# Two norms of a channel stage: one `pow` of eight columns a tile, or four columns a tile and eight for every second tile

## The chip, the cores and the metric

The kernel runs on one core of a Trainium2 chip. The metric is the device time of one launch in microseconds (us), median of several executions. TensorE (PE), VectorE (DVE), ScalarE (ACT), GpSimd (POOL) and SyncE (SP, which here only issues DMAs) run their own instruction streams and meet at semaphores.

## The reference, cut to what matters

An input of 32 images, 128 channels, 64x64 pixels goes through two layers. The change touches the first half of the second layer alone:

```python
# --- layer 1 ---
x = x + blur(_ln_c(x))            # norm over the 128 channels, eps 1e-6, then a 4x4 depthwise blur
t = tokens(x)
logits = _ln_t(t) @ gate_w.T      # norm over the same 128 channels, eps 1e-5
probs  = softmax(logits, axis=tokens); the 8 largest of each (image, expert) are kept
# _ln: (v - mean) / sqrt(var + eps)
```

So each pixel needs two inverse roots: one of the variance before the blur (the *first norm*, called `c` in the kernel), one of the variance after the blur is added (the *second norm*, called `t`). Both are computed as `(var + eps) ** -0.5` on POOL.

## The kernel before, in words

The whole kernel has five stages, one after the other. The change is in the third, the channel stage (`sync_c`, `tensor_c`, `scalar_c`, `gpsimd_c`, `vector_c`), which works from 3103 to about 4597 us of the profiled execution.

**Tiles and steps.** The 32 images are 16 pairs; a pair is 16 tiles of 128 channels x 512 pixels, the two images in turn. All engines run the same list of steps `c`, each engine doing in step `c` its part of several tiles: the helper `pipeline` writes the first 16 steps (and the last ones) out and runs the rest in a loop of 32 steps, two pairs an iteration. So once in two pairs, at the beginning of a step with `c % 16 == 0`, every engine goes through the loop's edge. I call `c % 16` the *position*, and 16 positions a *round*; what is done once a pair (below) always falls on the same position.

**What each engine does in step `c`, in this order.**

- DVE (`step` in `vector_c`): moments of the second norm for tile c-2 (`token_moments`: four `bn_stats` L1208 from PSUM, then four `bn_aggr` L1217 into `mom[..., 4:8]`), moments of the first norm for tile c+4 (the same into `mom[..., 0:4]`), the addition of the blurred tile c (L1278), and at even `c` the gate logits of tiles c-6 and c-5 (L1308, which needs the second norm's roots spread over rows, `rows_c`). Once a pair: at positions 9, 13, 1 and 5 a maximum of a quarter (L1294), at 6 the places of the eight largest (L1234), at 8 their marking (L1240), at 9 to 12 the four masks of the probabilities (L1248), at 10 a small scaling (L1255), at 13 the weighted sum of the chosen rows (L1260 to L1270).
- POOL (`step` in `gpsimd_c`): waits for both moments; `var_sum` = variances + eps for eight columns, four of tile c+4 and four of tile c-2 (L1135); `minus_c` (L1137); `root` = `pow` of all eight (L1143); `shift_c` = minus mean times root (L1148); then `x_ring` += `y_ring` for tile c+6 (L1160). At position 8 it also issues eight gathers (L1170), at position 12 it takes eight roots of the chosen rows (L1175, L1177).
- ACT: `tokens` copy of tile c-2 (L1091), four scalings of tile c+4 into `blur_in` by `shift_c` and `root` (L1099), copy of the moments of tile c-2 (L1105).
- PE: gates of tiles c-6, c-5 at even c (L1031), transposes of tile c-2 (L1039) and of tile c+4 (L1020, which needs POOL's addition and ACT's `blur_in` of step c-2), blur matmuls of tile c (L1058).
- SP: store of tokens c-3 (L958), store of tile c (L965), **at odd c** the store of the second norm's roots of two tiles to DRAM (L971), **at even c** their load spread over rows (L982, after the store of the step before has landed), then the load of tile c+8 (L927), at positions 0 to 7 the loads of `y_ring` (L935), at position 14 the store of a pair's probabilities, 2 MB (L1002). SP issues them strictly in this order, all on one DMA queue.

**Where DVE may run ahead of POOL.** `mom` has two places for each norm. `token_moments` waits, ahead of its `bn_aggr`, until POOL has read the place: at step c for `var_ready` of step c-2, for either norm. (`var_ready` counts L1135, one a step.)

Of the kernel before, what the change touches and what calls it, by code (L numbers as in the profile page):

```python
# [21 lines left out]
ALU = mybir.AluOpType  # L22
# [29 lines left out]
def metaformer(nc, x, herm_w, ffn_w, ffn_v, gamma, beta, blur, gate_w, gate_b, w1, w2, out, scratch):  # L52
# [19 lines left out]
    with ctx:  # L72
# [216 lines left out]
        var_sum = sb("var_sum", [P, 2, 2 * SUB], scope=scope_c)  # L289
        root = sb("root", [P, 4, 2 * SUB], scope=scope_c)  # L290
# [41 lines left out]
        root_ready = sem("root_ready")  # L332
        shift_c_ready = sem("shift_c_ready")
# [94 lines left out]
        outputs_loaded = sem("outputs_loaded")  # L428
        outputs_ready, OUTPUTS_BASE = gap_step, 2 * STREAMS + 3
        chosen_ready = sem("chosen_ready")  # L430
# [479 lines left out]
        def sync_c(sp):  # L910
# [39 lines left out]
            def step(r, c, has):  # L950
# [120 lines left out]
        def scalar_c(act):  # L1071
            def step(r, c, has):
# [20 lines left out]
                if has(4):  # L1093
# [3 lines left out]
                    for j in range(SUB):  # L1097
                        at = slice(j * P, (j + 1) * P)
                        ins = act.activation(blur_in[:, n % 8, at], p_x2[n % 2][:, at], ACT.Identity,  # L1099
                                             bias=shift_c[:, n % 2, j:j + 1], scale=root[:, c % 4, j:j + 1])  # L1100
# [11 lines left out]
        def gpsimd_c(pool):  # L1112
# [8 lines left out]
            for tile, part, value in ((both_eps, slice(0, SUB), 1e-6), (both_eps, slice(SUB, 2 * SUB), 1e-5),  # L1121
                                      (eps_t8, slice(0, 8), 1e-5), (half8, slice(0, 8), -0.5)):
                pool.memset(tile[:, part], value).then_inc(diag_step, 1)
            pool.wait_ge(diag_step, 8)

            def step(r, c, has):
                if has(-2) or has(4):

                    k = c % 2
                    lo, hi = (0 if has(4) else SUB), (2 * SUB if has(-2) else SUB)  # L1130
                    if has(-2):
                        wait_c(pool, mom_t_ready, r, c - 2)
                    if has(4):
                        wait_c(pool, mom_c_ready, r, c + 4)
                    pool.tensor_tensor(var_sum[:, k, lo:hi], mom[:, k, lo:hi, 1], both_eps[:, lo:hi], ALU.add).then_inc(var_ready, 1)  # L1135
                    if has(4):
                        pool.tensor_tensor(minus_c[:, k, :], mom[:, k, 0:SUB, 0], minus_one[:], ALU.mult).then_inc(minus_ready, 1)  # L1137
                    if has(0) and (not isinstance(r, int) or c >= 0):
                        alone(pool, blur_in_ready, 2 * PT * r + c + 1)
                    if not isinstance(r, int) or c >= 6:  # L1140
                        alone(pool, root_stored, 16 * (PT * r + (c - 4) // 2))
                    wait_c(pool, var_ready, r, c + 4)
                    pool.tensor_tensor(root[:, c % 4, lo:hi], var_sum[:, k, lo:hi], half8[:, lo:hi], ALU.pow).then_inc(root_ready, 1)  # L1143
                    if has(4):
                        wait_c(pool, root_ready, r, c + 4)
                        wait_c(pool, minus_ready, r, c + 4)
                        wait_c(pool, blur_in_ready, r, c + 2)
                        pool.tensor_tensor(shift_c[:, k, :], minus_c[:, k, :], root[:, c % 4, 0:SUB], ALU.mult)\  # L1148
                            .then_inc(shift_c_ready, 1)
# [31 lines left out]
        def vector_c(dve):  # L1181
# [23 lines left out]
            def token_moments(r, n, given, src, parts, parts_done, first, ready, used, back):  # L1205
# [4 lines left out]
                for s, ahead, per in used:  # L1210
                    wait_c(dve, s, r, n - back + ahead, per=per)
# [63 lines left out]
            def step(r, c, has):  # L1275
# [183 lines left out]
        def tensor_e(pe):  # L1459
            def step(r, c):  # L1460
                q = RING * r + c
                pe.wait_ge(chosen_ready, q + 1)
# [19 lines left out]
        def vector_e(dve):  # L1482
            dve.wait_ge(outputs_loaded, 64)
# [81 lines left out]
```

## Time and profile before

| what | value |
|---|---|
| median of three runs | 5171.03 us (5169.97 to 5182.0) |
| profiled execution: time | 5181.77 us |
| profiled execution: span, first to last instruction | 5179.8 us |
| busy share of the span: PE, DVE, POOL, ACT | 84%, 79%, 40%, 30% |
| channel stage | 3103 to 4597 us, 16 pairs |

The span is what the rows below are read from; it is 2 us shorter than the execution's own time, and 9 us longer than the median. Busy times leave out waits, semaphores and the issue of DMAs. "Idle before" is the time an engine stood still ahead of an instruction, with the one that ended it.

### The profile page before, as it was taken

To read this page: it belongs to the slowest core of one execution; us is meant where nothing else is said; L and a number is where in the kernel's file an instruction comes from. 1 tells how busy PE (TensorE), PEld (TensorE's weight loads), DVE (VectorE), ACT (ScalarE), POOL (GpSimd) and SP (SyncE) were. 2 spreads that over 40 slices of the span, in tenths; PEclk is the share of its full clock that TensorE was granted. 3 is DMA by queue.
4 is the path that set the end of the run, shared out by engine and by line. 5 is a ranking of instruction groups with operands and counts; after the bars stand their busy time and mean duration, and the time that the engine had idled before them with its cause. 6 is when DMAs were issued, how large, how long until landed. Compare 5 with 4: busy or idle time off the path is not lost. (4 is left out here: it accounts for less than half of the span.)

```text
span 5179.8 us, 76282 instructions
## 1 busy us (share of the span) xinstructions
PE 4354.1 (84%) x15697; PEld 2395.6 (46%) x15697; DVE 4095.7 (79%) x12864; ACT 1536.5 (30%) x3499; POOL 2078.2 (40%) x2514
## 2 busy tenths in 40 slices
PE   8999999999999999999969848776777777744777
PEld 4444444444444444444434316555555555522333
DVE  8999999999999999999968647788888888851444
ACT  2222222222222222222217634443344443410000
POOL 3333333333333333333310008777677777730000
PEclk9999999999999999999989869888898898967666
DMA  2333333333333333333349997677676776749999
GB/s 75 110 108 95 109 94 108 94 108 106 96 111 91 111 91 112 100 102 109 93 170 376 399 343 243 223 238 222 218 246 218 231 246 206 245 169 352 368 413 369
DMA packets 497466, 973.14 MB, mean 188 GB/s; under 512 B 111216, under 2 KB 113712, under 8 KB 484848
## 3 DMA queue, kind: packets, MB, share of 16 engines
q1 hardware_dynamic: 492528, 960.58, 55.9%
q0 software_dynamic: 4608, 9.58, 0.8%
q14 instruction: 296, 2.42, 0.2%
q8 instruction: 34, 0.56, 0.0%
HBM read 530.62 MB, written 439.35 MB: 187 GB/s over the span
## 5 line engine op out<-in xcount | busy, mean ns | idle before, releaser
L545 PE MATMUL psum<-basis,herm 128*128 128x512 f32 x4608 | 2146.2, 593 | 0.0
L545 PEld LDWEIGHTS psum<-basis,herm 128*128 128x128 f32 x4608 | 819.5, 191 | 737.6 <-issue 671.4
L701 DVE SCALAR_TENSOR_TENSOR basis<-z,basis 128x512 f32<-128x512 f32 x1792 | 1127.1, 675 | 0.0
L596 ACT ACTIVATE z<-psum 128x512 f32<-128x512 f32 x256 | 152.9, 597 | 1936.1 <-PE psum L531 1936.1
L624 POOL TENSOR_TENSOR rstd<-var_eps,minus_half 128x4 f32<-128x4 f32 x512 | 680.3, 1329 | 40.2
L622 POOL TENSOR_TENSOR var_eps<-moments,eps_t 128x4 f32<-128x4 f32 x256 | 141.2, 551 | 1338.5 <-DVE moments L679 902.8
L1058 PE MATMUL psum<-band,blur_in 128*128 128x320 f32 (+4 forms) x2944 | 674.9, 384 | 0.0
L1099 ACT ACTIVATE blur_in<-psum,shift_c,root 128x128 f32<-128x128 f32 x1024 | 385.7, 457 | 768.2 <-POOL shift_c L1148 761.1
L1058 PEld LDWEIGHTS psum<-band,blur_in 128*128 128x128 f32 x2944 | 550.6, 212 | 115.9 <-issue 25.2
L674 DVE BATCH_NORM_STATS2 sub_stats<-psum 128x6 f32<-128x128 f32 x2048 | 450.8, 280 | 2.9 <-PE psum L562 1.7
L1143 POOL TENSOR_TENSOR root<-var_sum,half 128x8 f32<-128x8 f32 (+1 forms) x262 | 424.8, 1621 | 0.7
L1020 PE MATMUL psum<-ident,x_ring 128*128 128x128 f32 x1024 | 183.8, 309 | 279.8 <-ACT blur_in L1099 230.2
L1471 PE MATMUL psum<-prob_in,chosen 64*128 64x512 f32 x512 | 296.9, 862 | 144.7 <-DMA x_in<-x_dram 82.0
L1160 POOL TENSOR_TENSOR x_ring<-x_ring,y_ring 128x512 f32<-128x512 f32 x256 | 391.6, 1530 | 59.0 <-DMA x_ring<-x_dram 40.0
L587 ACT ACTIVATE z_tm<-psum,shift,rstd 128x128 f32<-128x128 f32 x1024 | 381.6, 451 | 18.3 <-DVE shift L687 17.2
L821 PE MATMUL psum<-chunk,v_t 128*128 128x512 f32 x624 | 290.5, 626 | 69.6 <-ACT chunk L883 35.4
L1501 DVE TENSOR_TENSOR x_in<-psum,x_in 128x512 f32<-128x512 f32 x256 | 168.4, 687 | 215.5 <-PE psum L1471 214.0
L844 DVE SCALAR_TENSOR_TENSOR chunk<-chunk,norm_a,psum 128x512 f32<-128x512 f32 x316 | 234.7, 746 | 118.9 <-DMA chunk<-wx_dram 45.7
L697 DVE TENSOR_TENSOR basis<-psum,basis 128x512 f32<-128x512 f32 x256 | 176.7, 690 | 128.4 <-ACT basis L598 128.4
L1020 PEld LDWEIGHTS psum<-ident,x_ring 128*128 128x128 f32 x1024 | 132.4, 159 | 302.5 <-POOL x_ring L1160 278.1
L1471 PEld LDWEIGHTS psum<-prob_in,chosen 64*128 64x128 f32 x512 | 125.5, 273 | 314.8 <-issue 298.4
L622 POOL TENSOR_TENSOR var_eps<-moments,eps_c 128x4 f32<-128x4 f32 x256 | 141.2, 552 | 320.1 <-DVE moments L679 320.1
(138 smaller groups left out, 5261.1 us busy)
## 6 DMA issues: line engine op xcount, KB each, us to landing
chunk<-wx_dram SPq DMA_DIRECT2D x40, 2048.0 KB, 19.7
token_dram<-tokens SPq DMA_DIRECT2D x256, 260.0 KB, 5.0
x_in<-in_x_dram SPq DMA_DIRECT2D x256, 256.0 KB, 3.0
x_dram<-x SPq DMA_DIRECT2D x256, 256.0 KB, 2.0
rstd_rows<-rstd_dram SPq DMA_DIRECT2D x256, 256.0 KB, 3.3
wx_dram<-wx SPq DMA_DIRECT2D x32, 2048.0 KB, 6.6
y_dram<-chunk SPq DMA_DIRECT2D x32, 2048.0 KB, 18.7
x_ring<-x_dram SPq DMA_DIRECT2D x256, 256.0 KB, 4.1
```

What stands on the lines that cost most here:

```text
L545: mm = pe.matmul(p_conv[c % 2][:], herm[:, k, :], basis[:, c % 2, k, :], start=(k == 0), stop=(k == DEG))
L587: ins = act.activation(dst[:, at], src[:, at], func, bias=bias[:, j:j + 1], scale=scale[:, j:j + 1])
L624: pool.tensor_tensor(result, added_eps[:, k, :], minus_half[:], ALU.pow).then_inc(ready, 1)
L674: ins = dve.bn_stats(parts[:, k, j, :], src[:, j * P:(j + 1) * P])
L701: dve.scalar_tensor_tensor(basis[:, k, d, :], z2[:, k, :], float(CENTRE[d]), basis[:, k, d - 2, :], ALU.subtract, ALU.mult).then_inc(basis ...
L821: pe.matmul(banks[k], v_t[:], before, start=True, stop=True).then_inc(product_done[k], 1)
L1020: mm = pe.transpose(bank[:, j * P:(j + 1) * P], src[:, j * P:(j + 1) * P], ident[:])
L1058: mm = pe.matmul(p_blur[c % 2][:, lo - first:hi - first], blur_in[:, n % 8, s % SUB * P:(s % SUB + 1) * P], band_cols[:, lo - s * P + P:hi ...
L1099: ins = act.activation(blur_in[:, n % 8, at], p_x2[n % 2][:, at], ACT.Identity, bias=shift_c[:, n % 2, j:j + 1], scale=root[:, c % 4, j:j ...
L1143: pool.tensor_tensor(root[:, c % 4, lo:hi], var_sum[:, k, lo:hi], half8[:, lo:hi], ALU.pow).then_inc(root_ready, 1)
L1160: pool.tensor_tensor(x_rows, x_rows, y_rows, ALU.add).then_inc(x2_ready, 1)
L1471: pe.matmul(banks[t][:], chosen[half, c, :], prob_in[half, c, t * TOK:(t + 1) * TOK], start=True, stop=True).then_inc(spread, 1)
```

## The change

The eight columns of `var_sum` and `root` are parted into tiles of their own for the first norm (`var_c`, `root_c`, four columns) and the second (`var_t`, `root_t`, four columns for each of two tiles). The first norm keeps its place in every step. The second norm's addition and `pow` leave it and are done at odd steps alone, for two tiles at once, between `shift_c` and the addition into `x_ring`. DVE's moments of the second norm now wait for `var_t_ready` (counted once in two steps) in place of `var_ready`; SP's store of the roots waits for `root_t_ready`. One memset of constants fewer; two semaphores of the last stage are shared with earlier ones with a base added, so that the two new ones fit. The rest of the kernel is the same.

```diff
@@ gpsimd_c, step
-                if has(-2) or has(4):
+                if has(4):
                     k = c % 2
-                    lo, hi = (0 if has(4) else SUB), (2 * SUB if has(-2) else SUB)
-                    if has(-2):
-                        wait_c(pool, mom_t_ready, r, c - 2)
-                    if has(4):
-                        wait_c(pool, mom_c_ready, r, c + 4)
-                    pool.tensor_tensor(var_sum[:, k, lo:hi], mom[:, k, lo:hi, 1], both_eps[:, lo:hi], ALU.add).then_inc(var_ready, 1)
...
+                    wait_c(pool, mom_c_ready, r, c + 4)
+                    pool.tensor_tensor(var_c[:, k, :], mom[:, k, 0:SUB, 1], eps_c[:], ALU.add).then_inc(var_ready, 1)
+                    pool.tensor_tensor(minus_c[:, k, :], mom[:, k, 0:SUB, 0], minus_one[:], ALU.mult).then_inc(minus_ready, 1)
+                    wait_c(pool, blur_in_ready, r, c + 2)
                     wait_c(pool, var_ready, r, c + 4)
-                    pool.tensor_tensor(root[:, c % 4, lo:hi], var_sum[:, k, lo:hi], half8[:, lo:hi], ALU.pow).then_inc(root_ready, 1)
...
+                    pool.tensor_tensor(root_c[:, c % 4, :], var_c[:, k, :], minus_half[:], ALU.pow).then_inc(root_ready, 1)
+                    wait_c(pool, root_ready, r, c + 4)
+                    wait_c(pool, minus_ready, r, c + 4)
+                    pool.tensor_tensor(shift_c[:, k, :], minus_c[:, k, :], root_c[:, c % 4, :], ALU.mult).then_inc(shift_c_ready, 1)
+                if has(-3) and c % 2 == 1:
+                    n = c - 3
+                    wait_c(pool, mom_t_ready, r, n + 1)
+                    wait(pool, root_t_ready, r, n // 2 - 1, unroll=PT)
+                    pool.sem_inc(passed, 1)
+                    pool.tensor_tensor(var_t[:], mom[:, :, SUB:2 * SUB, 1], both_eps[:].rearrange("p (k s) -> p k s", k=2), ALU.add)\
+                        .then_inc(var_t_ready, 1)
+                    if not isinstance(r, int) or n >= 4:
+                        alone(pool, root_stored, 16 * (PT * r + n // 2 - 1))
+                    wait(pool, var_t_ready, r, n // 2, unroll=PT)
+                    pool.tensor_tensor(root_t[:, n % 4:n % 4 + 2, :], var_t[:], half8[:].rearrange("p (k s) -> p k s", k=2), ALU.pow)\
+                        .then_inc(root_t_ready, 1)
@@ vector_c, token_moments
                 for s, ahead, per in used:
-                    wait_c(dve, s, r, n - back + ahead, per=per)
+                    if s is var_t_ready:
+                        wait(dve, s, r, n // 2 - 1, unroll=PT)
+                    else:
+                        wait_c(dve, s, r, n - back + ahead, per=per)
@@ vector_c, step
                     token_moments(r, c - 2, x3_turned, p_x3[c % 2], parts_t, parts_t_done, SUB, mom_t_ready,
-                                  ((tokens_ready, 0, 2), (var_ready, 6, 1)), 2)
+                                  ((tokens_ready, 0, 2), (var_t_ready, 0, 1)), 2)
@@ sync_c, step, odd c
-                    wait_c(sp, root_ready, r, n + 7)
+                    wait(sp, root_t_ready, r, n // 2, unroll=PT)
                     sp.sem_inc(passed, 1)
                     sp.dma_start(root_dram[n // 2 % 2, :, :].rearrange("i (p s) -> p i s", p=P),
-                                 root[:, (n + 2) % 4:(n + 2) % 4 + 2, SUB:2 * SUB]).then_inc(root_stored, 16)
+                                 root_t[:, n % 4:n % 4 + 2, :]).then_inc(root_stored, 16)
```

## Rows read from the trace of the kernel before

**Rows 1.** Page, part 1: busy us (share of the span) and instructions of each engine.
```profile
PE 4354.1 (84%) x15697; PEld 2395.6 (46%) x15697; DVE 4095.7 (79%) x12864; ACT 1536.5 (30%) x3499; POOL 2078.2 (40%) x2514
```

**Rows 2.** Stretches: us; busy PE, PEld, DVE, ACT, POOL; clock, DMA share, GB/s.
```profile
3601.20:3696.00 94.80, 71.26 (x345) 53.88 (x345) 78.53 (x315) 38.21 (x103) 68.39 (x92) 0.84 0.71 228
3649.00:3659.00 10.00, 9.81 (x57) 7.58 (x56) 9.10 (x43) 4.55 (x14) 9.40 (x14) 1.00 0.98 366
3659.00:3661.00 2.00, 1.97 (x14) 1.62 (x13) 1.71 (x14) 1.98 (x6) 1.56 (x2) 1.00 0.21 76
```

**Rows 3.** Waits of the channel stage: us in total, times, longest us.
```profile
ACT blur_in L1099 <- POOL shift_c L1148: 761.1, 254, 63.7
```

**Rows 4.** Groups by form, POOL, channel stage: busy us, mean ns of one.
```profile
L1143 POOL TENSOR_TENSOR root<-var_sum,half 128x8 f32<-128x8 f32 x250 | 412.6, 1650 | 0.2
L1143 POOL TENSOR_TENSOR root<-var_sum,half 128x4 f32<-128x4 f32 x12 | 12.2, 1014 | 0.5
```

**Rows 5.** Timeline, positions 7 to 11 of one round: start us, us, idle before.
```profile
3597.59 0.20 POOL L1135 TENSOR_TENSOR var_sum<-mom,both_eps 128x8 f32<-128x8 f32 x1 [5.98 <-DVE mom L1217]
...
3613.65 0.38 DVE L1217 BATCH_NORM_AGGREGATE mom<-parts_t 128x2 f32<-128x6 f32 x4
...
3614.90 0.22 POOL L1135 TENSOR_TENSOR var_sum<-mom,both_eps 128x8 f32<-128x8 f32 x1
...
3617.61 1.57 DVE L1255 TENSOR_SCALAR weight<-weight,exp_inv 128x8 f32<-128x8 f32 x1
...
3617.72 1.51 ACT L1099 ACTIVATE blur_in<-psum,shift_c,root 128x128 f32<-128x128 f32 x4 [8.54 <-POOL shift_c L1148]
...
3624.67 0.69 DVE L1278 TENSOR_TENSOR x_ring<-psum,x_ring 128x512 f32<-128x512 f32 x1 [2.75 <-PE psum L1058]
...
3625.08 1.54 POOL L1160 TENSOR_TENSOR x_ring<-x_ring,y_ring 128x512 f32<-128x512 f32 x1
...
3625.28 2.43 DVE L1248 SCALAR_TENSOR_TENSOR prob<-logits,prob 128x1024 f32<-128x1024 f32 x1
```

**Rows 6.** Timeline, POOL at position 12: an addition and a `pow` of eight columns.
```profile
3634.12 0.21 POOL L1175 TENSOR_TENSOR chosen_var<-chosen_rows,eps_t 128x8 f32<-128x8 f32 x1
...
3636.02 0.20 POOL L1135 TENSOR_TENSOR var_sum<-mom,both_eps 128x8 f32<-128x8 f32 x1
```

**Rows 7.** Timeline, another round, positions 10 and 11.
```profile
3898.33 0.38 DVE L1217 BATCH_NORM_AGGREGATE mom<-parts_t 128x2 f32<-128x6 f32 x4
...
3900.73 0.21 POOL L1135 TENSOR_TENSOR var_sum<-mom,both_eps 128x8 f32<-128x8 f32 x1
...
3904.91 0.38 DVE L1217 BATCH_NORM_AGGREGATE mom<-parts_t 128x2 f32<-128x6 f32 x4 [1.59 <-ACT tokens L1105]
...
3908.98 0.69 DVE L1278 TENSOR_TENSOR x_ring<-psum,x_ring 128x512 f32<-128x512 f32 x1 [1.77 <-PE psum L1058]
3909.59 1.22 DVE L1248 SCALAR_TENSOR_TENSOR prob<-logits,prob 128x1024 f32<-128x1024 f32 x1
```

**Rows 8.** Timeline, positions 14 to 2, no loop's edge between: SP's issues, DVE's wait.
```profile
3648.27 0.35 SPq L1002 DMA_DIRECT2D prob_dram<-prob  x1
...
3651.28 0.41 SPq L971 DMA_DIRECT2D root_dram<-root  x1
...
3659.04 1.11 SPq L982 DMA_DIRECT2D rows_c<-root_dram  x2
...
3663.05 0.69 DVE L1308 TENSOR_TENSOR logits<-psum,rows_c 128x512 f32<-128x512 f32 x1 [1.58 <-DMA rows_c<-root_dram]
```

**Rows 9.** Timeline, the same places where the loop's edge lies between.
```profile
3555.39 1.07 SPq L927 DMA_DIRECT2D x_ring<-x_dram  x1
...
3562.68 0.33 SPq L958 DMA_DIRECT2D token_dram<-tokens  x1
```

**Rows 10.** Timeline: a root of POOL (position 9), a mask of DVE (10).
```profile
3615.21 1.67 POOL L1143 TENSOR_TENSOR root<-var_sum,half 128x8 f32<-128x8 f32 x1
...
3616.42 1.22 DVE L1248 SCALAR_TENSOR_TENSOR prob<-logits,prob 128x1024 f32<-128x1024 f32 x1
```

More of the change, by code:

```diff
@@ L288, in metaformer @@
         mom = sb("mom", [P, 2, 2 * SUB, 2], scope=scope_c)
-        var_sum = sb("var_sum", [P, 2, 2 * SUB], scope=scope_c)
-        root = sb("root", [P, 4, 2 * SUB], scope=scope_c)
+        var_c = sb("var_c", [P, 2, SUB], scope=scope_c)
+        var_t = sb("var_t", [P, 2, SUB], scope=scope_c)
+        root_c = sb("root_c", [P, 4, SUB], scope=scope_c)
+        root_t = sb("root_t", [P, 4, SUB], scope=scope_c)
         minus_c = sb("minus_c", [P, 2, SUB], scope=scope_c)
@@ L332, in metaformer @@
         root_ready = sem("root_ready")
+        var_t_ready = sem("var_t_ready")
+        root_t_ready = sem("root_t_ready")
         shift_c_ready = sem("shift_c_ready")
@@ L426, in metaformer @@
         scope_e.close()
-        outputs_loaded = sem("outputs_loaded")
+        outputs_loaded, LOADED_BASE = c_loaded, 80
         outputs_ready, OUTPUTS_BASE = gap_step, 2 * STREAMS + 3
-        chosen_ready = sem("chosen_ready")
+        chosen_ready, CHOSEN_BASE = hid_t_ready, BUNCHES
         pair_loaded, PAIR_BASE = [slots[1] for slots in chunk_loaded], 16 * len(range(1, CHUNKS, RING_B))
@@ L1099, in step @@
                         ins = act.activation(blur_in[:, n % 8, at], p_x2[n % 2][:, at], ACT.Identity,
-                                             bias=shift_c[:, n % 2, j:j + 1], scale=root[:, c % 4, j:j + 1])
+                                             bias=shift_c[:, n % 2, j:j + 1], scale=root_c[:, c % 4, j:j + 1])
                     ins.then_inc(blur_in_ready, 1)
@@ L1119, in gpsimd_c @@
                                    pattern=[[-1, 4], [1, IMG_W]], channel_multiplier=-1).then_inc(diag_step, 1)
[L1121 to L1124, printed above, removed]
+            for tile, value in ((both_eps, 1e-5), (eps_t8, 1e-5), (half8, -0.5)):
+                pool.memset(tile[:], value).then_inc(diag_step, 1)
@@ L1126, in step @@
+            pool.wait_ge(diag_step, 7)
             def step(r, c, has):
-                if has(-2) or has(4):
+                if has(4):
                     k = c % 2
-                    lo, hi = (0 if has(4) else SUB), (2 * SUB if has(-2) else SUB)
-                    if has(-2):
-                        wait_c(pool, mom_t_ready, r, c - 2)
-                    if has(4):
-                        wait_c(pool, mom_c_ready, r, c + 4)
-                    pool.tensor_tensor(var_sum[:, k, lo:hi], mom[:, k, lo:hi, 1], both_eps[:, lo:hi], ALU.add).then_inc(var_ready, 1)
[L1136 to L1141, printed above, removed]
-                    wait_c(pool, var_ready, r, c + 4)
-                    pool.tensor_tensor(root[:, c % 4, lo:hi], var_sum[:, k, lo:hi], half8[:, lo:hi], ALU.pow).then_inc(root_ready, 1)
[L1144 to L1149, printed above, removed]
@@ L1461, in step @@
                 q = RING * r + c
-                pe.wait_ge(chosen_ready, q + 1)
+                pe.wait_ge(chosen_ready, q + 1 + CHOSEN_BASE)
                 pe.wait_ge(pair_loaded[c], 48 * r + 48 + PAIR_BASE)
```

2 lines of the change are left out of this document (1 added, 1 removed).

## The prediction

> **What bounds the kernel now.** I read the page's busy shares first: PE is busy 84% and DVE 79% of the launch, POOL 40% [rows 1]. That average is made by other stages. In the stretch that holds one round of the channel stage (94.8 us) DVE is busy 78.5 us, PE 71.3 and POOL 68.4 [rows 2]: no engine fills it, so the round is a chain that passes from one to another, and what counts is which wait ends last where. The list of waits puts ACT waiting for POOL's `shift_c` on top, 761 us in 254 waits [rows 3]. This is what the change goes for, and it misleads: ACT is idle most of the time and would wait for something in any case. So I followed one round in the timeline, always asking what released whom. It falls into three parts.
>
> Positions 7 to 11 are POOL's. The addition at position 7 starts when DVE's moments come (idle 5.98); from there POOL has no idle time except inside its eight gathers, until the addition at position 9, 17.31 us later. ACT waits 8.54 for that step's `shift_c`, PE waits for ACT, and DVE's addition of the blurred tile of position 11 waits 2.75 for PE [rows 5].
>
> From that addition on, through the masks and the weighted sum of position 13, to the moments of position 15, DVE runs almost without a gap: this part is DVE's.
>
> Positions 15 to 7 are the DMA queue's. SP issues the store of the roots of position 15, and can issue the load of them (L982) only when it has landed, 7.76 us later; the logits of position 2 then wait 1.58 for that load [rows 8]. SP's queue goes on so, one store, one landing, one load, every two steps up to the logits of position 6, whose search (L1234) releases the moments of position 7. In this part POOL is a step or more ahead of SP.
>
> **The change part by part.** A `pow` of eight columns takes 1.650 us, of four 1.014 [rows 4]: each step's first chain is 0.64 shorter. The second norm's pair of instructions costs POOL what the addition and `pow` of eight chosen columns cost now, 1.90 from the start of the first to the start of what follows [rows 6]. It stands at odd steps behind `shift_c` and before the addition into `x_ring`. POOL's work in a round thus grows by 8 x 1.90 - 16 x 0.64 = 5.0 us.
>
> *(a) Positions 7 to 9.* Up to `shift_c` of position 9 there are three shorter chains and one second-norm pair (that of position 7; position 9's own comes behind): 1.90 - 3 x 0.64 = -0.02. I take 0. The expected gain is eaten here, on the one stretch where POOL sets the pace.
>
> *(b) DVE's new wait at position 10.* Before, DVE could take the second norm's moments of an even step c once POOL had read those of c-2. Now it needs `var_t` of step c-1, which at position 9 lies behind the gathers. DVE did this aggregate at 3613.65 while POOL's position 9 began at 3614.90 [rows 5]. After the change position 9 begins 1.90 - 2 x 0.64 = 0.62 later, and `var_t` ends some 1.75 into it (two starts of 0.16, a root of 1.08 with its gap, `shift_c` 0.15, itself 0.2), so DVE stands until 3617.3, 3.6 us. Queued behind it are the first norm's moments, the addition, the logits and mask 10, and for them wait SP's store and PE's later gates. What hides it: `weight`, which took 1.57 beside POOL's addition, falls to about 0.2 as that addition is over by then, and there is the idle 2.75 before the addition of position 11 [rows 5]. 3.6 - 1.35 < 2.75: nothing is lost in a round like this. In the other kind of round DVE's aggregate came 2.40 before POOL's position 9, so it stands 4.8 us, plus some 0.4 as mask 10 then meets POOL's addition; idle time to absorb it is 1.59 + 1.77 plus 0.5 before the moments in between [rows 7]. 1.3 stays in the one shown. I laid this sum beside all rounds: of 14 whole rounds five are of the first kind (0 to 0.2), nine of the second (0.1 to 1.4). Together +10 us. Bounds: 0, if `var_t` comes early enough, and 14 x 1.4 = 20.
>
> *(c) Mask 11.* In the five rounds of the first kind mask 11 takes 2.43 since POOL's addition began 0.20 before it; in the others 1.22 [rows 5, 7]. Now POOL takes the first root then and its addition comes some 3 us later, so the mask runs at 1.22 and DVE, which sets the pace there, is 1.2 earlier: 5 x -1.2 = -6. Bounds: 0 and -6.
> The trace also shows that a root of POOL doesn't hold a mask: mask 10 starts 1.21 after a root that lasts 1.67 and still takes 1.22 [rows 10]. The Trainium skill (SBUF — State Buffer, "SBUF: two separate sides") has POOL and a DVE instruction with two SBUF inputs exclude each other for the whole instruction, whoever starts first. For the additions the trace agrees (2.43 against 1.22); for the roots it does not, and by that rule mask 11 would start only behind the new root, which I price among the rivals from rows.
>
> *(d) The root store of position 15.* `root_t` ends behind `root_c`, `shift_c` and `var_t`, some 3.5 us into its step in place of 2.0, and SP takes the store as soon as it may: it is issued 1.5 later, in each round, with everything that SP has queued behind it (the load of x, the stores of the next step). Does it land later? At 3648.27 the 2 MB of probabilities went out on the same queue, and the DMA engines are busy 0.98 of the stretch 3649 to 3659, then 0.21: the store issued at 3651.28 landed when that backlog was worked off [rows 2, 8]. Issued at 3652.8 it is still in the backlog. So where no loop's edge follows (8 rounds) I take 0.2 each, +2 (bounds 0 and 1.5 each).
> Behind this sentence alone stands a rule: the Trainium skill (DMA: Bandwidth & Descriptors, "Queues, rings and completion order") says that a DMA's completion increment lands only after every earlier write of that DMA engine; by it the landing is tied to the probabilities and not to the issue, and the trace's drop from 0.98 to 0.21 at the landing agrees.
> Where the edge follows (7 rounds), SP ends its step 15 at about 3556.46 and starts position 0 at 3562.68 [rows 9], by then the store has landed; what shifts is the start of the edge, +1.5, and part of it is spent under the same backlog: 0.7 each, +5 (bounds 0 and 1.5 each). POOL enters the edge 1.25 later too, with its next chain 0.64 shorter, and is then still ahead of SP.
>
> *(e) The later odd steps.* At positions 1, 3 and 5 the store waits for SP's own queue and not for POOL, whose roots were ready 4 us or more before in the round shown; +2 there costs nothing. If that cover went, each would cost what is over, up to 1. POOL's addition is up to 1.25 later at odd steps and PE's transposes of position 1, 3 and 7 with it; behind them is the wait of 1.58 for the row load [rows 8], which takes it up. The other DVE waits for `var_t` (positions 8, 12, 14, 0, 2) are met or cost under 1 us on DVE where it has slack before POOL's position 9. The memset and the shared semaphores: 0. At the end of the stage the last roots are eight columns and not four: +1.
>
> Sum: 0 + 10 - 6 + 2 + 5 + 1 = +12 us. Against the profiled execution's 5181.8 (span 5179.8 and 2.0 around it) this is 5193.8; the median of the three runs is 10.7 below that execution, so the median after should be 5183.
>
> **The rivals.**
> *The shorter chain gets through (faster).* Where POOL stands idle until DVE's moments come, its `shift_c` is 0.64 earlier: positions 7, 12, 14, 3, 5, 6. If each were on the path, 6 x 0.64 x 15 rounds = 58 less: 5113. For it: the 761 us of waits [rows 3]. Against: behind position 7 the gathers' stretch takes it back (a), behind 12 and 14 DVE has no gap, and from 15 on SP sets the pace.
> *The root store lands 1.5 later in each round (slower).* (d) at its upper bound, 15 x 1.5 = 22 in place of 7: +28, 5199. It decides if the landing follows the issue, that is if the backlog has passed before the store by the time it is issued. For it: later stores of the round land 5 to 6 us after their issue with no 2 MB ahead. Against: rows 2.
> *DVE's stall at position 10 is absorbed (no change).* -6 + 8 = +2: 5173. For it: up to 3.9 us of idle time ahead of the addition of position 11.
> *A root holds a mask.* Mask 11 then starts when the four-column root ends, 0.9 late, and the gain (c) is 0.3 a round: 5188. Against: rows 10.
> *POOL becomes the bound.* 15 x 5.0 = 75: 5246. Against: it is busy 68.4 of 94.8 [rows 2].
>
> **How the numbers follow.** Forecast 0.35, the store later 0.27, the stall absorbed 0.19, the shorter chain 0.09 (in whole or part), a root holds a mask 0.07, POOL the bound 0.03. A change of under 0.3%, 15.5 us, can't be told from none here. Faster is the shorter chain and a sliver of the absorbed stall: 0.10. Within 0.3% is up to 5186.5: the absorbed stall, about two thirds of the forecast, a little of the rest: 0.47. Slower: 0.43. The terms' own bounds give -6 + 0 at one end (5165) and 20 + 12 + 10.5 + 1 = 43 at the other (5214); I give 5158 to 5210, which reaches into the faster rival and leaves out 2 in 10.
>
> **What would show it.** In the profile after: `pow` groups of 128x4 x256 at 1.01 and of 128x8 x128 at 1.65; POOL's position 9 about 17.9 after position 7; DVE idle 3 to 5 us before the second norm's aggregate of position 10, released by POOL's `var_t`; mask 11 at 1.2 in nearly all rounds; SP's root store of position 15 about 4.5 after the 2 MB store, its rows' load still some 10 to 11 after that; waits for the row load at positions 2, 4 and 6 as before; a round 0.8 us longer on average. I am wrong if rounds shrink (then a place where POOL waits for DVE was on the path), or if the rows' load moves by the full 1.5 or the round by more than 2 us.

## The result, and the profile after

The kernel after takes 5203.8 us (median of four runs, 5202.6 to 5207.5), the kernel before 5171.3 (four runs, 5170.0 to 5182.0): a ratio of 1.0059, 95% interval 1.0046 to 1.0072. That is 32 us slower. The forecast was 12 slower, which could not have been told from no change: the time lies in the stated range (5158 to 5210), but the size was missed by 20 us, and the larger part of what was measured has a cause that the sum doesn't hold (below).

The page of the kernel after, busy us of each engine, against [rows 1]:

```profile
PE 4348.6 (84%) x15697; PEld 2395.6 (46%) x15697; DVE 4088.8 (79%) x12864; ACT 1534.9 (30%) x3499; POOL 2177.7 (42%) x2757
```

Only POOL has more to do, 99.5 us, in 243 more instructions. The working had 15 x 5.0 = 75. Its groups in the channel stage, by form (busy us, mean ns of one, idle before), against [rows 4]:

```profile
L1138 POOL TENSOR_TENSOR root_c<-var_c,minus_half 128x4 f32<-128x4 f32 x256 | 268.2, 1048 | 6.3 <-POOL minus_c L1135 6.3
L1153 POOL TENSOR_TENSOR root_t<-var_t,half 128x8 f32<-128x8 f32 x125 | 210.1, 1681 | 9.8
...
L1134 POOL TENSOR_TENSOR var_c<-mom,eps_c 128x4 f32<-128x4 f32 x256 | 66.5, 260 | 213.3 <-DVE mom L1225 212.8
L1141 POOL TENSOR_TENSOR shift_c<-minus_c,root_c 128x4 f32<-128x4 f32 x256 | 61.5, 240 | 20.1
```

The forms are the ones forecast. Unheld, the small ones take 0.20 and the root 1.02; the means of 0.26, 0.24 and 1.05 are some long ones among them, which the timeline shows below. One round in numbers (the stretch's us; busy PE, PEld, DVE, ACT, POOL; clock, DMA share, GB/s), and the 10 us from about the store of the probabilities on, and the 2 behind them, against [rows 2]:

```profile
3604.60:3700.40 95.80, 70.64 (x345) 53.70 (x345) 75.94 (x313) 38.12 (x101) 75.53 (x106) 0.86 0.70 228
3656.00:3666.00 10.00, 7.20 (x33) 5.62 (x33) 8.29 (x41) 4.19 (x13) 8.89 (x15) 0.84 0.99 369
3666.00:3668.00 2.00, 2.00 (x14) 1.15 (x11) 0.70 (x3) 1.43 (x5) 1.84 (x4) 0.95 0.17 42
```

POOL has 7.1 more than in the round of before, but still 20 us free, and the round is 1.0 longer. The waits of the channel stage (us in total, times, longest), against [rows 3]:

```profile
ACT blur_in L1103 <- POOL shift_c L1141: 778.7, 256, 63.8
...
PE psum L1024 <- POOL x_ring L1165: 312.0, 94, 12.7
POOL var_c L1134 <- DVE mom L1225: 212.8, 104, 6.8
...
DVE mom L1225 <- POOL var_t L1148: 83.9, 40, 4.6
...
PE psum L1024 <- ACT blur_in L1103: 9.0, 8, 3.5
```

The same view of the kernel before, its lines on PE's transposes (L1020 there, L1024 here), which the rows ahead of the prediction left out:

```profile
PE psum L1020 <- ACT blur_in L1099: 230.2, 79, 13.1
...
PE psum L1020 <- POOL x_ring L1160: 35.0, 24, 3.5
```

This is the finding. Before, PE's transposes waited for ACT, which waits for `shift_c`, in 79 waits; 24 ended with POOL's addition into `x_ring`. After, 94 waits and 312 us end with that addition, and 8 with ACT. The two lines together grew only from 265 to 321 us, so it is the releaser that changed, not so much the sum. The change made the first of POOL's two results earlier and the second later, and the transposes need both. The timeline of the kernel after shows where: positions 9 to 12 of the round that [rows 5] show of before (start us, us, idle before and its releaser), then SP's stores and the load of [rows 8], then the logits of position 2.

```profile
3623.07 0.22 POOL L1134 TENSOR_TENSOR var_c<-mom,eps_c 128x4 f32<-128x4 f32 x1
...
3623.44 1.04 POOL L1138 TENSOR_TENSOR root_c<-var_c,minus_half 128x4 f32<-128x4 f32 x1
3624.56 0.20 POOL L1141 TENSOR_TENSOR shift_c<-minus_c,root_c 128x4 f32<-128x4 f32 x1
3624.71 0.20 POOL L1148 TENSOR_TENSOR var_t<-mom,both_eps 128x8 f32<-128x8 f32 x1
3624.79 1.50 ACT L1103 ACTIVATE blur_in<-psum,shift_c,root_c 128x128 f32<-128x128 f32 x4 [7.27 <-POOL shift_c L1141]
3624.99 1.64 POOL L1153 TENSOR_TENSOR root_t<-var_t,half 128x8 f32<-128x8 f32 x1
3625.16 0.38 DVE L1225 BATCH_NORM_AGGREGATE mom<-parts_t 128x2 f32<-128x6 f32 x4 [3.37 <-POOL var_t L1148]
...
3626.59 1.51 POOL L1165 TENSOR_TENSOR x_ring<-x_ring,y_ring 128x512 f32<-128x512 f32 x1
...
3627.93 1.26 DVE L1256 SCALAR_TENSOR_TENSOR prob<-logits,prob 128x1024 f32<-128x1024 f32 x1
3628.07 1.18 POOL L1134 TENSOR_TENSOR var_c<-mom,eps_c 128x4 f32<-128x4 f32 x1
...
3628.16 1.12 PE L1024 MATMUL psum<-ident,x_ring 128*128 128x128 f32 x4 [8.00 <-POOL x_ring L1165]
...
3629.18 0.25 DVE L1263 TENSOR_SCALAR weight<-weight,exp_inv 128x8 f32<-128x8 f32 x1
...
3632.97 0.69 DVE L1286 TENSOR_TENSOR x_ring<-psum,x_ring 128x512 f32<-128x512 f32 x1 [0.94 <-PE psum L1062]
3633.58 1.22 DVE L1256 SCALAR_TENSOR_TENSOR prob<-logits,prob 128x1024 f32<-128x1024 f32 x1
3633.68 1.18 POOL L1141 TENSOR_TENSOR shift_c<-minus_c,root_c 128x4 f32<-128x4 f32 x1
...
3638.53 1.22 DVE L1256 SCALAR_TENSOR_TENSOR prob<-logits,prob 128x1024 f32<-128x1024 f32 x1
3638.54 2.09 POOL L1138 TENSOR_TENSOR root_c<-var_c,minus_half 128x4 f32<-128x4 f32 x1
...
3655.56 0.36 SPq L1006 DMA_DIRECT2D prob_dram<-prob  x1
...
3660.18 0.37 SPq L975 DMA_DIRECT2D root_dram<-root_t  x1
...
3666.51 1.11 SPq L986 DMA_DIRECT2D rows_c<-root_dram  x2
...
3670.91 0.68 DVE L1316 TENSOR_TENSOR logits<-psum,rows_c 128x512 f32<-128x512 f32 x1
```

And of before, the two rows that set PE's start at position 11:

```profile
3617.64 1.51 POOL L1160 TENSOR_TENSOR x_ring<-x_ring,y_ring 128x512 f32<-128x512 f32 x1
...
3619.37 1.09 PE L1020 MATMUL psum<-ident,x_ring 128*128 128x128 f32 x4 [7.41 <-ACT blur_in L1099]
```

Before, the addition began 0.08 ahead of ACT's `blur_in` of the same step (3617.72, [rows 5]) and both took 1.51: they were ready together, and PE began 4.47 after POOL's position 9 (3614.90). So it is in all 14 whole rounds of the trace: the addition ends 0.07 to 0.08 ahead of `blur_in`, and the profile names ACT. After, `blur_in` is ready at 3626.29, but `root_t` keeps the addition back to 3626.59, which ends at 3628.10, and PE begins 5.09 after position 9 (3623.07), 1.7 later than if it began 0.14 behind `blur_in`, as it did before. Everything behind hangs on it: PE's blur, the addition of position 11, the masks.

### The profile page after: what moved, and what is told of

Same layout as the page of the kernel before. It is cut to its first block and busy times, and to the rows that moved or that the text cites. A ratio compares the mean times of both kernels' runs of the same rounds, so it can differ in the third digit from the quotient of the medians.

```text
span 5201.9 us, 76709 instructions
## 1 busy us (share of the span) xinstructions
PE 4348.6 (84%) x15697; PEld 2395.6 (46%) x15697; DVE 4088.8 (79%) x12864; ACT 1534.9 (30%) x3499; POOL 2177.7 (42%) x2757
## 5 line engine op out<-in xcount | busy, mean ns | idle before, releaser
L1103 ACT ACTIVATE blur_in<-psum,shift_c,root_c 128x128 f32<-128x128 f32 x1024 | 384.7, 456 | 778.7 <-POOL shift_c L1141 778.7
L1024 PE MATMUL psum<-ident,x_ring 128*128 128x128 f32 x1024 | 184.3, 309 | 335.5 <-POOL x_ring L1165 326.0
L1024 PEld LDWEIGHTS psum<-ident,x_ring 128*128 128x128 f32 x1024 | 132.9, 159 | 357.6 <-POOL x_ring L1165 326.8
L1138 POOL TENSOR_TENSOR root_c<-var_c,minus_half 128x4 f32<-128x4 f32 x256 | 268.2, 1048 | 6.3 <-POOL minus_c L1135 6.3
L738 DVE TENSOR_TENSOR wx<-psum,rstd_rows 128x512 f32<-128x512 f32 x256 | 263.6, 1030 | 8.0 <-DMA rstd_rows<-rstd_dram 5.1
```

The source lines that it names most:

```text
L1024: mm = pe.transpose(bank[:, j * P:(j + 1) * P], src[:, j * P:(j + 1) * P], ident[:])
```

## What was measured in every kernel

Four times in a round, in us and averaged over 14 rounds of one trace: POOL's position 9, the start of PE's transposes of position 11, POOL's position 12, and the next position 7 (the length of the round). A step of POOL is timed here, position 7 included, by its second instruction, `minus_c`, less the 0.15 by which that follows the first when nothing holds it; PE's start is counted from the `minus_c` of position 7 itself. So where a mask of DVE holds the first instruction of a step, the step shows here as up to 1 us late, and "PE behind position 9" is 0.15 less than in the timeline rows. The last column is the median time, less that of the kernel before on the same chip (5171.3 for the change; 5173.7 for e1 to e4, 5174.3 for e5 to e8, 5180.5 for the last four), with the ratio's 95% interval.

```
kernel                      pos 9  PE, 11  pos 12  round   time (ratio)
before                      17.82  21.76   31.68   93.99
after                       18.59  23.53   33.79   95.67  +32.5 (1.0046-1.0072)
e1_root9_late               18.64  21.85   34.66   95.05  +25.8 (1.0037-1.0064)
e2_root_late                18.42  21.64   34.40   95.69  +34.9 (1.0046-1.0073)
e3_mom4                     18.81  24.84   34.48   96.88  +48.8 (1.0076-1.0104)
e4_pair9_late_mom4          18.55  22.74   33.60   95.17  +27.1 (1.0040-1.0068)
e5_before_extra9            17.78  23.29   33.38   95.61  +30.3 (1.0046-1.0073)
e6_before_extra3            17.75  21.61   31.49   94.09   +2.0 (1.0000-1.0019)
e7_mom4_masks9              18.73  23.66   33.68   95.68  +33.7 (1.0050-1.0077)
e8_pair9_late_mom4_masks9   18.68  21.89   32.84   94.29  +11.5 (1.0014-1.0032)
e9_before_masks9            18.06  21.84   31.73   94.11   -3.6 (0.9980-0.9998)
e10_pairs9_11_late          18.74  21.96   32.74   94.17   +4.5 (0.9999-1.0017)
e12_halves67                17.84  21.20   31.96   93.32   -5.6 (0.9984-1.0002)
e6c_before_extra7           19.39  23.39   33.96   95.99  +27.5 (1.0028-1.0056)
```

Before to after the round grows by 1.68; 15 x 1.68 = 25 us, and the two profiled executions differ by 5203.9 - 5181.8 = 22. The medians differ by 10 more because the execution of before that was profiled was its slowest. So it is for all kernels here: 15 times the growth of the round agrees within 6 us with the difference of the two profiled executions, and the last column can be up to 10 us off that, as the medians are of other executions and chips.

## The experiments

**Is it the root at position 9?** First what the theory takes away, then what it adds. `e1_root9_late` moves only `root_t` of position 9 behind the addition:

```diff
                 shift_c(c); var_t
-                root_t                       # every odd step
+                if c % PT != 9: root_t
                 x_ring addition
+                if c % PT == 9: root_t
```

> The changed kernel with one edit: at position 9 alone the second norm's pow stands behind POOL's addition into x_ring and not before it (the small addition var_t stays before). Theory (the addition of position 9 is late): PE's transposes of position 11 wait for that addition; it comes 1.6 earlier, so they start about 22.0 after position 7 begins and not 23.5; DVE, which still stands 3.4 to 4.6 for var_t, keeps 0 to 1 us of idle time ahead of its addition of position 11, so the round gains 0.8 to 1.5: 5203.8 - 11 to 21 = 5183 to 5193. Rival (DVE's wait for var_t at position 10 is what costs): the wait is unchanged, so 5203 +- 2. Rival (the late root store of position 15 costs): unchanged, 5203 +- 2.

`e5_before_extra9` is the kernel before with nothing but a second root at that place, whose result nobody reads:

```diff
+                if has(6) and c % PT == 9:
+                    pool.tensor_tensor(spare[:], eps_t8[:], half8[:], ALU.pow)
                 if has(6):                   # the x_ring addition
```

> The kernel before with one idle root of eight columns (1.65 us, its result unused) put before POOL's addition into x_ring at position 9 alone; nothing else of the change. Theory (what is late is that addition): PE's transposes of position 11 start 1.6 later (23.4 after position 7 begins, not 21.8), all behind them follows, the round grows by 1.1 to 1.7: 5171 + 15 to 24 = 5186 to 5195. Rival (DVE's wait for var_t or the root store cost): neither is in this kernel, 5171 +- 4.

Measured +30.3: one unread instruction of 1.64 us a round, 25 us of POOL's time, costs as much as the whole change, with intervals that all but coincide. (By the rounds it is 15 x 1.62 = 24, by the two profiled executions 20.) Its timeline at position 9:

```profile
3240.32 0.21 POOL L1136 TENSOR_TENSOR var_sum<-mom,both_eps 128x8 f32<-128x8 f32 x1
...
3242.53 1.64 POOL L1152 TENSOR_TENSOR spare<-eps_t,half 128x8 f32<-128x8 f32 x1
...
3244.15 1.51 POOL L1163 TENSOR_TENSOR x_ring<-x_ring,y_ring 128x512 f32<-128x512 f32 x1
...
3245.71 1.12 PE L1021 MATMUL psum<-ident,x_ring 128*128 128x128 f32 x4 [9.54 <-POOL x_ring L1163]
```

PE begins 5.39 after position 9, and the releaser is the addition, as in the kernel after. So the delay is shown by itself: nothing of the second norm, no new wait of DVE and no moved store is needed for it. The round grew by 1.62, within the 1.1 to 1.7 that was expected; the median, against that of the kernel before on the same chip, is 6 to 15 above the 15 to 24 of the expectation, and no run here says why.

`e1` moved the transposes of position 11 back to 21.85, as expected, but won only 7 of the 11 to 21 us by the medians, with intervals that meet, and 15 x 0.62 = 9 by the rounds. The transposes of position 13 are at 33.7, as in the kernel after (31.3 in the kernel before): the delay has moved one odd step on. Its timeline at positions 11 and 12:

```profile
3250.22 1.22 DVE L1268 SCALAR_TENSOR_TENSOR prob<-logits,prob 128x1024 f32<-128x1024 f32 x1
3250.28 2.04 POOL L1138 TENSOR_TENSOR root_c<-var_c,minus_half 128x4 f32<-128x4 f32 x1
...
3252.83 1.64 POOL L1155 TENSOR_TENSOR root_t<-var_t,half 128x8 f32<-128x8 f32 x1
...
3254.43 1.52 POOL L1173 TENSOR_TENSOR x_ring<-x_ring,y_ring 128x512 f32<-128x512 f32 x1
...
3255.78 1.25 DVE L1268 SCALAR_TENSOR_TENSOR prob<-logits,prob 128x1024 f32<-128x1024 f32 x1
3255.90 1.18 POOL L1134 TENSOR_TENSOR var_c<-mom,eps_c 128x4 f32<-128x4 f32 x1
...
3256.00 0.66 PE L1024 MATMUL psum<-ident,x_ring 128*128 128x128 f32 x4 [2.48 <-POOL x_ring L1173]
```

The mask of position 11 begins 0.06 ahead of the root, which takes 2.04 in place of 1.02; the pair and the late addition come behind it, and now PE's transposes of position 13 wait. In 13 of the 14 rounds a mask holds the root of position 11 or the `minus_c` ahead of it, and in 13 of 14 the mask of position 12 holds POOL's first instruction there, `var_c`, for 1.18 and not 0.20: POOL begins position 12 at 33.74 (33.79 in the kernel after), and the 34.66 of the table is this hold. DVE, which still waits for `var_t`, has no idle time left ahead of its addition of position 11, and that addition starts 0.7 later than in the kernel before.

**At which odd steps does it matter?** `e6_before_extra3` puts the same unread root at position 3, `e6c_before_extra7` at position 7 (the 9 of the diff above replaced).

> The same idle root at position 3, where the prediction had SP's queue set the pace. Theory: PE and POOL have cover there, 5171 +- 4. Rival (POOL's work costs wherever it stands): as much as at position 9, 5186 to 5195.

> The kernel before with an idle pow of eight columns (1.65 us, its result is used by nothing) in POOL's queue ahead of the addition of position 7. Theory (POOL's stretch from position 7 to 9 is on the path): the step of position 9 comes 1.65 later in each of 15 rounds, +20 to +30: 5191 to 5204. Rival (this stretch is hidden behind DVE or SP): 5171 to 5178.

Position 3: +2.0, with an interval of 0 to 10, and a round 0.10 longer: nothing that can be told from noise. That fits the prediction's (e), by which the row load is what is late there; no run shows this by itself. Position 7: +27.5 (by the ratio 15 to 29), the start of position 9 moved by 1.57, and the round is 2.00 longer. So the same 1.65 us are free at one place and cost at least their full length in each round at another. POOL's stretch from position 7 to the transposes of position 11 is the path, as the prediction's first part had it.

**All of `root_t` behind the additions.** `e2_root_late`: the edit of `e1` at every odd step.

> As the run before, but at every odd step. Theory: position 9 gains as there, the other positions' additions have cover and give nothing; the root store of position 15 goes out 1.5 later still (6 us behind the 2 MB store), so the load of the rows moves by 0 to 1.5: 5183 to 5205. If the store is tied to the backlog of the 2 MB store, the load stays 10 to 11 (12 with the loop's edge) behind it; if the backlog is over by then, it moves by up to 1.5 and the run is slower than the one before by up to 20 us. Rival (any addition that comes late at an odd step costs): faster than the one before.

Measured +34.9, more than was expected and no better than the change itself. The transposes of position 11 are at 21.64, but position 12 is at 34.40, its first instruction held by the mask as in `e1`, and the root store of position 15 is now issued 6.0 and 5.7 behind the store of the probabilities (4.6 and 4.3 in the kernel after). The load that follows is still issued 10.6 behind the 2 MB store on average, and 12.5 where the loop's edge lies between (10.7 and 12.3 in the kernel after). This rules out the rival that the load follows the issue of the store. What `e2` loses against `e1` lies behind that: from the store of the probabilities to the next position 7 it takes 0.9 more in each round, 43.8 against 42.9 without the edge. So not every later odd step has cover for such a delay; which of them costs it was not tested.

**Without DVE's new wait.** `e3_mom4` gives the second norm's moments four places instead of two, so that DVE never waits for `var_t` of the pair just before. POOL's order is that of the change.

```diff
-        mom = sb("mom", [P, 2, 2 * SUB, 2], scope=scope_c)
+        mom = sb("mom", [P, 2, SUB, 2], scope=scope_c)
+        mom_t = sb("mom_t", [P, 4, SUB, 2], scope=scope_c)
-                        wait(dve, s, r, n // 2 - 1, unroll=PT)
+                        wait(dve, s, r, n // 2 - 2, unroll=PT)
```

> The changed kernel with the second norm's moments in four places and not two, so that DVE waits for the var_t of four tiles back and never stands at position 10. Theory: DVE's 3.4 to 4.6 us of waiting go and turn into idle time ahead of its addition of position 11, which PE releases at the same time as before: 5203 +- 3. Rival (DVE's wait is what costs): the round falls by 1.7 or more, to 5180 or below.

The wait is gone, and the kernel is 16 us slower than with it. Position 9:

```profile
3244.93 2.14 POOL L1139 TENSOR_TENSOR root_c<-var_c,minus_half 128x4 f32<-128x4 f32 x1
3244.94 1.22 DVE L1270 SCALAR_TENSOR_TENSOR prob<-logits,prob 128x1024 f32<-128x1024 f32 x1
...
3249.19 1.51 POOL L1174 TENSOR_TENSOR x_ring<-x_ring,y_ring 128x512 f32<-128x512 f32 x1
...
3250.76 1.11 PE L1025 MATMUL psum<-ident,x_ring 128*128 128x128 f32 x4 [10.35 <-POOL x_ring L1174]
```

DVE, not stopped any more, brings the mask of position 10 just when POOL takes `root_c` of position 9, and the root is held for 1.1 (so in 13 of the 14 rounds). Here that is on the path: PE begins 6.03 after position 9 on average in place of 4.94. DVE's wait had kept the mask away. If that is the cause, moving the mask away must win the whole 16 back. `e7_mom4_masks9` does it:

```diff
-        MASK_AT = {9: 0, 10: 1, 11: 2, 12: 3}
+        MASK_AT = {9: (0, 1), 11: (2,), 12: (3,)}
```

> The kernel with four places for the second norm's moments (5222.5, slower than the change itself), and DVE's mask of position 10 done at position 9 behind the other, so that it runs beside the gathers. Theory (with DVE no longer held back, its mask 10 starts 0.01 after POOL's four-column root of position 9, which then takes 2.14 and not 1.02, and that chain sets the pace): the root is back at about 1.05, PE's transposes of position 11 come 1.1 earlier, and the run falls by 14 to 18, to 5204 to 5209, the time of the change. Rival (the four places cost by something else): 5220 +- 4.

+33.7 against +48.8, with PE 4.93 after position 9: the time of the kernel after, now with no wait for `var_t`. So taking DVE's wait away wins nothing, even with the mask out of the way. The two kernels differ in both, the wait and the place of the mask, and no run has the mask moved with the wait kept; that the wait costs nothing by itself is thus argued and not shown.

**Pair, wait and mask together.** `e4_pair9_late_mom4` is `e3` with the pair of position 9 (`var_t` and `root_t`) behind the addition; `e8_pair9_late_mom4_masks9` has the mask moved as well.

> Both at once: four places for the second norm's moments, and at position 9 both instructions of the second norm behind the addition into x_ring. Theory: PE's transposes of position 11 come 21.7 after position 7 begins as in the kernel before, DVE is ready for them, mask 11 is not stretched: V15 as before or up to 1 us earlier, 5165 to 5180, and the two edits give more together than each alone. Rival (late root store): only the part of the round up to position 15 is as before, total 5190.

> The kernel with four places and the second norm's pair behind the addition at position 9 (5200.8), with the same move of mask 10. Theory: its root of position 9 was held by the mask as well; free of it PE's transposes of position 11 come at 21.9 as in the kernel before, and the run falls by 10 to 16, to 5185 to 5191. What then is left against the kernel before is POOL's longer stretch up to position 12. Rival (root held by a mask is no part of it): 5201 +- 4.

`e4` won 22 on `e3` and missed what was expected of it. The mask of position 10 now meets the addition itself in eight of 14 rounds, as here, and the root in five:

```profile
3244.39 1.21 DVE L1270 SCALAR_TENSOR_TENSOR prob<-logits,prob 128x1024 f32<-128x1024 f32 x1
3244.39 2.58 POOL L1174 TENSOR_TENSOR x_ring<-x_ring,y_ring 128x512 f32<-128x512 f32 x1
```

With the mask away (`e8`) it is +11.5, and the transposes of position 11 are back at 21.89. `e7` and `e8` ran on the same chip and differ in the place of this one pair: 22 us by the medians, 15 x 1.39 = 21 by the rounds. That is what the pair ahead of the addition of position 9 costs, found by taking it away, beside the 24 to 30 of `e5`, found by putting a root in. Both causes, the pair ahead of the addition at position 9 and POOL held by the mask, are thus worth 37 us of the 49 of `e3`.

**What is left.** `e10_pairs9_11_late` puts the pair of position 11 behind the addition too; `e12_halves67` also takes the even tile's half of the pair out of position 7 and puts it at the end of position 6, where POOL waits for DVE's moments anyway.

```diff
+                if halves and c % PT == 6: first_half()     # var_t and root_t of 4 columns
+                if halves and c % PT == 7: second_half()    # the other 4, ahead of the addition
```

> The kernel with four places for the second norm's moments, its pair behind the addition at position 9, and masks 9 and 10 at position 9 (5185.8 on an earlier chip run), now with the pair of position 11 behind the addition too. Theory (what stays late there is the addition of position 11, which PE's transposes of position 13 wait for): position 12's step of DVE comes 1 to 1.5 us earlier than in that kernel in the rounds in which it is late, half of them, and the whole is 5174 to 5182. Rival (what stays is lost ahead of position 9, by the pair of position 7): 5183 to 5188.

> As e10_pairs9_11_late, with the second norm's pair of position 7 split: the even tile's four-column root at the end of position 6, where POOL waits for DVE's moments anyway, and only the odd tile's at position 7. Theory (POOL's stretch from position 7 to 9 is on the path, and each 0.6 us put into it costs 0.6 a round): 8 to 9 us less than e10_pairs9_11_late. Rival (the stretch has slack): the same as e10_pairs9_11_late within 3.

`e10` is at +4.5 and `e8` was at +11.5, on different chips and with intervals that meet (0.9999 to 1.0017, 1.0014 to 1.0032); the round differs by 0.12, some 2 us, and position 12 is only 0.1 earlier. The expected 1 to 1.5 in half the rounds didn't come, and its timeline shows one reason, in two rounds at position 11:

```profile
3248.93 1.22 DVE L1270 SCALAR_TENSOR_TENSOR prob<-logits,prob 128x1024 f32<-128x1024 f32 x1
3249.02 2.00 POOL L1139 TENSOR_TENSOR root_c<-var_c,minus_half 128x4 f32<-128x4 f32 x1
...
3344.03 1.02 POOL L1139 TENSOR_TENSOR root_c<-var_c,minus_half 128x4 f32<-128x4 f32 x1
...
3344.11 1.22 DVE L1270 SCALAR_TENSOR_TENSOR prob<-logits,prob 128x1024 f32<-128x1024 f32 x1
```

Where the mask is first by 0.09, the root is held, and position 12, where the next mask holds POOL too, comes at 33.38 by the table's measure; where the root is first by 0.08, neither is held, and position 12 comes at 32.46. `e12` is 10.0 below `e10` on the same chip, with position 9 0.90 and the round 0.85 earlier (15 x 0.85 = 13), as expected of a path that runs through position 7.

Against the kernel before, `e12` has 0.9984 to 1.0002: no difference shown. The change can be brought to where it costs nothing; none of these kernels wins with it.

**The mask alone.** `e9_before_masks9` is the kernel before with the moved mask only.

> The kernel before with the masks of quarters 0 and 1 both at position 9 (quarter 1 stood at position 10); 11 and 12 as they were. Theory (a mask meets POOL's instructions of the next position, and POOL's lateness at positions 7 to 9 reaches PE): before, mask 10 runs into POOL's step of position 9, whose shift_c and parts of ACT's wait are held some 0.5 us; freeing them makes PE's transposes of position 11 about 0.5 us earlier, 5160 to 5174. Rival (before has no such collision on the path, and the second mask at position 9 only makes DVE later there, since DVE is the one that is late at position 9): 5175 to 5185.

-3.6 us, 0.9980 to 0.9998, and in the trace no gain: position 9 is 0.24 later, PE's transposes at 21.84 against 21.76, the round 94.11 against 93.99. What the mask no longer takes from `shift_c` of position 9 (0.72 to 0.84 in four of 14 rounds of before, where 0.20 is free of it) it costs ahead of it. A gain of a thousandth that the trace doesn't show isn't claimed.

## Why the prediction was right or wrong, point by point

*What bounds the kernel* was read rightly as to POOL, and `e5`, `e6` and `e6c` show it: POOL sets the pace at positions 7 and 9 (a root there costs its length), not at position 3 (a root there is free).

*(a) Positions 7 to 9: 0.* Right for what it counted: `shift_c` of position 9 ends 20.27 after position 7 on average, 20.24 before. With the pair of 9 away and no mask in the way (`e8`) the transposes are 0.13 later than before. Position 9 began 0.77 later, against the 0.62 of (b).

**The step that failed** is the one on POOL's additions in (e): "POOL's addition is up to 1.25 later at odd steps and PE's transposes of position 1, 3 and 7 with it". It names three positions whose lateness the row load takes up, and leaves out position 9, where there is no such cover. There the transposes went from 3.94 to 4.94 behind position 9, which with the later position 9 makes 1.77 a round; priced at 0, it measured 22 us (`e7` to `e8`, taken away) to 30 (`e5`, put in), 21 to 24 by the rounds: the larger part of the 32 at least. Taken away alone (`e1`) it gives back only 7 to 9, since the masks and DVE's wait then hold what was hidden. Step (a) had put the pair of 9 aside with the words that it "comes behind" `shift_c`; it does, but ahead of the other thing that PE needs. The rows for it were in the trace of before: the wait on PE named ACT alone, while the addition was ready 0.07 us earlier, in every round. A releaser is the last of several; how far the next one was behind wasn't asked.

*(b) DVE's wait at position 10: +10.* The wait itself came as forecast (3.4 and 4.6 against 3.6 and 4.8, released by `var_t`, and `weight` at 0.25), its price didn't: DVE still has 0.75 to 1.65 idle ahead of the addition of position 11, because PE is late by then. In `e7` the wait is gone and the time is the same, so no price shows in this kernel. In `e1`, where PE isn't late, it is on the path: DVE has no idle time left at that place, and its addition of position 11 starts 0.7 later than before, 15 x 0.7 = 11, near the forecast 10. What the step had wrong was that PE would be in time.

*(c) Mask 11: -6.* It takes 1.22 in all 14 rounds, as forecast. (The five rounds of before have 2.12 to 2.43 and not 2.43 each.) The gain doesn't arrive: in 12 of the 14 rounds the mask now holds an instruction of POOL's at position 11 for 0.8 to 1.1 us, `shift_c` in seven (3633.68) and `root_t` in five, and POOL starts position 12 on average 4.96 behind DVE's addition of position 11, 4.91 before.

*(d) The root store: +2 and +5.* The store is issued 4.6 and 4.3 behind the 2 MB in place of 3.0 and 2.7, the 1.5 of the working; the load comes 0.4 later without the edge (10.7 against 10.3), and with it not later at all (12.3 against 12.5). So the first term was 3 and the second 0. From the store of the probabilities to the next position 7 the round takes 0.3 more without the edge and 0.7 less with it, so on balance this part adds nothing: the whole growth lies between position 7 and that store. The DMA engines stay at 0.99 and fall to 0.17 in the 2 us in which the load is issued, and `e2`, with a store issued yet 1.4 later, has its load at the same time. The trace agrees with the rule of the Trainium skill (DMA: Bandwidth & Descriptors, "Queues, rings and completion order") that a completion increment lands only after every earlier write of its DMA engine.

*(e) Positions 1, 3 and 5.* Right at position 3, the one that was tested (`e6`), though the 0.9 a round that `e2` loses there or later shows the cover to be small. Of the other waits of DVE for `var_t`, said to be "met or cost under 1 us", the one at position 8 is 1.35 to 1.68 long in every round; no run shows it to cost anything.

*The rivals.* The shorter chain didn't get through. The store's lateness, whose 5199 lay nearest to the time, was not the cause: a near number from a wrong mechanism. That the forecast's own range holds the time is luck in the same sense, as it was drawn for other terms. The absorbed stall was right that no price of the stall shows, and gave 5173, as it too left the addition out. That a root holds a mask was wrong, but its reverse is true: a mask holds a root. The Trainium skill (SBUF — State Buffer, "SBUF: two separate sides") has POOL and a DVE instruction with two SBUF inputs exclude each other, the first for its whole length, and (c) took [rows 10] to speak against it for all roots. The kernel after and `e1` agree with it where the mask is first (a root of 2.09 and 2.04 for 1.02). Where the root is first the traces differ from it: in `e3` the root is first by 0.01 and is held all the same, in `e10` it is first by 0.08 and neither is held (3344.03).

## What to carry to other kernels

When a chain of one engine makes two results that the same consumer needs, price both: look at the releaser that the profile names and at the one that ended just before it, for an instruction put between the two makes the second the last. Then put such an instruction behind both, or where its engine stands idle for someone else; where in the round it stands decides between nothing and its full length each time. And a wait may be what keeps two engines apart: before taking one away, look what the freed engine will run into.

## What the runs showed of the hardware

A `pow` of POOL and a mask of DVE (two large operands in SBUF) collide or not within a few hundredths of a microsecond. In the channel stage of the 14 traces a mask overlaps a root 433 times (masks that follow straight on another left out). In 78 of them the mask starts between 0.18 ahead of the root and 0.03 behind it, and the root takes 1.96 to 2.14 in place of 1.02 (four columns), or 2.54 to 2.73 in place of 1.65 (eight). In all others the mask starts 0.03 or more behind the root, and neither is held, as in [rows 10]. The mask isn't held by a root in any of them (at most 1.26). The small operations (0.20) are held in the same way, for what is left of the mask, up to 1.29. POOL's addition into `x_ring` (1.51) behaves otherwise, as here both are held: with the mask first by up to 0.1 the addition takes 2.51 to 2.60, and with the addition first by 0.01 the mask takes 2.61 in place of 1.22. That the root reads its operands at its very start would explain the difference, but was only argued.
